# Memory attention: q and k projected by three float32r products in place of one float32 product

## The edit

The weights of q, k and their rotated copies are split once, ahead of the loop, into a high part (rounded to float32r) and a low part (the rest): ScalarE makes the high parts, VectorE and GpSimd the low ones, and VectorE turns the columns of both. A fill's float32 product becomes high x x_high, high x x_low and low x x_high. x is split right after it is copied out of PSUM, a step sooner, since q now needs its parts too. To make room, the scores, the exponentials and some other tiles move into a buffer that is free in this stage.

```diff
-        w_rot = sb("w_rot", [P, 2 * INNER])
+        qk_high, qk_low = sb("qk_high", [P, 2 * INNER], F32R), sb("qk_low", [P, 2 * INNER], F32R)
+        rot_high, rot_low = sb("rot_high", [P, 2 * INNER], F32R), sb("rot_low", [P, 2 * INNER], F32R)
...
-            def fill(bank, weights, column, full):
+            def fill(bank, high, low, column, full):
 
                 for k in range(4):
-                    last = nc.tensor.matmul(front_ps[bank][:, k * P:(k + 1) * P], weights[:, column + k * P:column + (k + 1) * P], xnT[:, :],
-                                            start=(k == 0), stop=True, skip_group_check=True)
+                    out, cols = front_ps[bank][:, k * P:(k + 1) * P], slice(column + k * P, column + (k + 1) * P)
+                    nc.tensor.matmul(out, high[:, cols], x_high[:, :], start=(k == 0), stop=False, skip_group_check=True)
+                    nc.tensor.matmul(out, high[:, cols], x_low[:, :], start=False, stop=False, skip_group_check=True)
+                    last = nc.tensor.matmul(out, low[:, cols], x_high[:, :], start=False, stop=True, skip_group_check=True)
                 last.then_inc(full, 1)
...
                 if half == 0:
-                    pe.wait_ge(s.xnT_ready, f + 1)
+                    wait_alone(pe, s.x_split, at(f, 2, 2), s.passed)
...
             def split_x(f):
-                wait(act, s.v_full, at(f, 2, 0))
                 wait_alone(act, s.xnT_ready, f + 1, s.passed)
                 nc.scalar.copy(x_high[:, :], xnT[:, :]).then_inc(s.x_split, 1)
...
                 soft_exp(w)
                 copy_phi(w)
                 if more:
-                    split_x(w + 1)
                     front(w + 1)
                 back(w)
                 if more:
                     copy_v(w + 1)
                 if more and not (isinstance(w, int) and w == TILES - 2):
                     copy_x(w + 2)
+                    split_x(w + 2)
...
+            pool.wait_ge(s.qk_high_done, 2)
+            nc.gpsimd.tensor_tensor(qk_low[:, INNER:2 * INNER], w_qkv[:, INNER:2 * INNER], qk_high[:, INNER:2 * INNER].bitcast(F32),
+                                    ALU.subtract).then_inc(s.k_low_done, 1)
...
                     back_x(w - 1)
+                if more:
+                    split_x(w + 1)
                 back_u(w, 0)
                 back_u(w, 1)
                 softmax_2(w)
                 back_o(w, 0)
-                if more:
-                    split_x(w + 1)
                 back_o(w, 1)
...
+            dve.wait_ge(s.qk_high_done, 1)
+            nc.vector.tensor_tensor(qk_low[:, 0:INNER], w_qkv[:, 0:INNER], qk_high[:, 0:INNER].bitcast(F32), ALU.subtract).then_inc(s.q_low_done, 1)
             for k in range(2):
                 columns = slice(k * INNER, (k + 1) * INNER)
-                pairs = w_qkv[:, columns].rearrange("p (i two) -> p i two", two=2)
-                turned_w = w_rot[:, columns].rearrange("p (i two) -> p i two", two=2)
-                nc.vector.tensor_scalar(turned_w[:, :, 0], pairs[:, :, 1], -1.0, None, ALU.mult).then_inc(s.w_turned, 1)
-                nc.vector.tensor_copy(turned_w[:, :, 1], pairs[:, :, 0]).then_inc(s.w_turned, 1)
+                dve.wait_ge((s.q_low_done, s.k_low_done)[k], 1)
+                for part, turned_part in ((qk_high, rot_high), (qk_low, rot_low)):
+                    pairs = part[:, columns].bitcast(F32).rearrange("p (i two) -> p i two", two=2)
+                    turned_w = turned_part[:, columns].rearrange("p (i two) -> p i two", two=2)
+                    nc.vector.tensor_scalar(turned_w[:, :, 0], pairs[:, :, 1], -1.0, None, ALU.mult).then_inc(s.w_turned, 1)
+                    nc.vector.tensor_copy(turned_w[:, :, 1], pairs[:, :, 0]).then_inc(s.w_turned, 1)
+                if k == 0:
+                    split_x(0)
```

More of the change, by code:

```diff
@@ L1467, in memory_attention_stage @@
         phi_k, v = sb("phi_k", [P, INNER]), sb("v", [P, INNER])
-        s_sb, e_sb, eT = (sb(n, [P, HEADS, SEG]) for n in ("scores", "exps", "expsT"))
+        s_sb, e_sb, eT = (kept.wide[:, i, :].rearrange("p (h n) -> p h n", n=SEG) for i in (8, 6, 7))
         smax, ssum, srec = (sb(n, [P, HEADS]) for n in ("smax", "ssum", "srec"))
@@ L1471, in memory_attention_stage @@
         rden = sb("rden", [P, 4, 2, 4])
-        held = sb("held", [P, 2, 2, 4, DH])
-        o = sb("o", [P, INNER])
-        oT = sb("oT", [P, PAIRS, P])
+        joined_rows = kept.wide[:, 0:6, :].rearrange("p (i two) d -> p i (two d)", two=2)
+        held = joined_rows[:, 0, :].rearrange("p (a b c d) -> p a b c d", a=2, b=2, c=4)
+        o = joined_rows[:, 1, :]
+        oT = joined_rows[:, 2, :].rearrange("p (k d) -> p k d", d=P)
         front_ps = [ctx.enter_context(nc.psum_tensor(f"m_front{i}", [P, 512], F32)) for i in range(4)]
@@ L1479, in memory_attention_stage @@
                                     "rope_done elu_ready phi_ready phik_full phik_copied scores_read soft_step soft_shift soft_exp pT_ready "
-                                    "back_full back_step held_ready u_ready o_ready mem_done oT_ready x_done w_turned joined x_split v_split")
+                                    "back_full back_step held_ready u_ready o_ready mem_done oT_ready x_done qk_high_done q_low_done k_low_done w_turned joined x_split v_split")
         out_ps = back_ps[:, 2, 0:D]
@@ L1507, in fill_q @@
                 if half == 0:
-                    pe.wait_ge(s.xnT_ready, f + 1)
+                    wait_alone(pe, s.x_split, at(f, 2, 2), s.passed)
                 wait(pe, s.phik_copied, at(f, 2, half - 1))
-                fill(2 * half, w_qkv, 512 * half, s.q_full)
+                fill(2 * half, qk_high, qk_low, 512 * half, s.q_full)
                 wait(pe, s.scores_read, f)
-                fill(2 * half + 1, w_rot, 512 * half, s.q_full)
+                fill(2 * half + 1, rot_high, rot_low, 512 * half, s.q_full)
             def fill_k(f, half):
                 pe.wait_ge(s.q_copied, at(f, 2, half + 1))
-                fill(2 * half, w_qkv, INNER + 512 * half, s.k_full)
+                fill(2 * half, qk_high, qk_low, INNER + 512 * half, s.k_full)
             def fill_k_turned(f, half):
                 pe.wait_ge(s.rot_done, at(f, 4, half + 1))
-                fill(2 * half + 1, w_rot, INNER + 512 * half, s.k_turned_full)
+                fill(2 * half + 1, rot_high, rot_low, INNER + 512 * half, s.k_turned_full)
             def fill_v(f):
-                wait_alone(pe, s.x_split, at(f, 2, 2), s.passed)
                 for half in range(2):
@@ L1633, in _ @@
             turn_x(0)
-            pe.wait_ge(s.w_turned, 2)
+            pe.wait_ge(s.q_low_done, 1)
+            pe.wait_ge(s.w_turned, 4)
             for half in range(2):
                 fill_q(0, half)
-            pe.wait_ge(s.w_turned, 4)
+            pe.wait_ge(s.k_low_done, 1)
+            pe.wait_ge(s.w_turned, 8)
             for half in range(2):
@@ L1720, in tile @@
                     copy_x(w + 2)
+                    split_x(w + 2)
             nc.scalar.activation(beta[:, :], beta_in[:, :], ACT.Sigmoid).then_inc(s.set_up, 1)
-            nc.scalar.copy(v_high[:, :], w_qkv[:, 2 * INNER:3 * INNER]).then_inc(s.v_split, 1)
+            for k in range(2):
+                nc.scalar.copy(qk_high[:, k * INNER:(k + 1) * INNER], w_qkv[:, k * INNER:(k + 1) * INNER]).then_inc(s.qk_high_done, 1)
             copy_x(0)
             split_x(0)
+            nc.scalar.copy(v_high[:, :], w_qkv[:, 2 * INNER:3 * INNER]).then_inc(s.v_split, 1)
             front(0)
@@ L1728, in _ @@
             copy_x(1)
+            split_x(1)
             in_tiles(act, tile)
@@ L1939, in _ @@
             add_back(nc, dve, X, kept.back, 1, kept.back_in[1], s.joined)
-            split_x(0)
             front_rope(0, 0, 0)
```

## What the kernel has to compute

```python
xn = (x - mu) / jnp.sqrt(var + 1e-05) * ln_g + ln_b
q, k, v = jnp.split(xn @ w_qkv, 3, axis=-1)          # 16 heads of 64, INNER = 1024
qr, kr = rope(q, pos), rope(k, pos)                  # t * cos + rot(t) * sin
# for each segment of 32 tokens, with (mem, z) carried on:
scores = jnp.where(mask, qr @ kr.T * SCALE, -jnp.inf)
sdpa = softmax(scores) @ v
mem_out = elu1(q) @ mem / (elu1(q) @ z + 1e-06)
out = beta * mem_out + (1.0 - beta) * sdpa
prev_v = (elu1(k) @ mem) / (elu1(k) @ z)
mem = mem + elu1(k).T @ (v - prev_v);  z = z + elu1(k).sum()
# after the loop: x = x + out @ w_out
```

## Where the time went without the edit

| what | value |
|---|---|
| time, median of 3 runs | 2692.94 us (2687.89 to 2694.4) |
| the profiled execution: its time, its span | 2689.12 us, 2687.3 us |
| TensorE matmul busy, share of the span | 2030.2 us, 76% |
| VectorE busy, share of the span | 1974.4 us, 73% |
| ScalarE busy, GpSimd busy | 1418.4 us, 1073.4 us |
| stretch 340 to 1062 us (memory stage): PE, DVE, ACT, POOL busy | 654.24, 657.91, 330.89, 370.92 us of 722 |
| granted TensorE clock in that stretch | 0.99 |

### Its profile

The page is one execution under the profiler, slowest core; times in us unless marked ns, Lnnn a source line. Parts: engine busy times, 40 slices in busy tenths (PEclk is TensorE's granted clock), DMA queues, the critical chain, the costliest instruction groups (busy, mean ns, idle before and its releaser), DMA issues. The chain is left out here.

```text
span 2687.3 us, 85259 instructions
## 1 busy us (share of the span) xinstructions
PE 2030.2 (76%) x34174; PEld 1643.1 (61%) x34174; DVE 1974.4 (73%) x4641; ACT 1418.4 (53%) x2304; POOL 1073.4 (40%) x929
## 2 busy tenths in 40 slices
PE   3777479999999998668738896764666667768895
PEld 2566468888888887547626896643222234546895
DVE  4777589999999998677764443487999988854443
ACT  1545434444444443345525453255999988745452
POOL 3645535555555553564545464102100000035463
PEclk7789789999999999668958898676555568868997
DMA  5122300000000000012251223002333200021224
GB/s 120 40 86 79 117 3 0 0 0 0 0 0 0 0 0 2 26 57 80 67 154 39 80 77 110 0 0 31 58 53 62 47 1 1 2 86 38 84 77 120
DMA packets 103658, 120.90 MB, mean 45 GB/s; under 512 B 23224, under 2 KB 85288, under 8 KB 102848
## 3 DMA queue, kind: packets, MB, share of 16 engines
q1 hardware_dynamic: 82544, 80.39, 12.4%
q0 software_dynamic: 18176, 37.79, 4.2%
q10 hardware_dynamic: 2768, 0.55, 0.2%
HBM read 60.00 MB, written 46.20 MB: 40 GB/s over the span
## 5 line engine op out<-in xcount | busy, mean ns | idle before, releaser
L2496 DVE CUSTOM_DVE_ANT_0 be_logs<-be_joint,be_logs 128x1024 f32<-128x1024 f32 x256 | 293.3, 1220 | 10.3 <-ACT be_logs L2479 9.2
L2479 ACT ACTIVATE be_logs<-be_joint,b_tiny 128x1024 f32<-128x1024 f32 x256 | 284.2, 1116 | 19.3 <-PE be_joint L2464 11.9
L2464 PE MATMUL be_joint<-be_parts_k,be_parts_q 64*128 64x512 f32 x512 | 202.2, 789 | 109.0 <-DVE be_sums L2496 91.4
L446 POOL DMA_INDIRECT d_pairs<-s_y_tile,s_x_tiles x156 | 178.9, 1147 | 129.7 <-DVE s_y_tile L1386 102.6
L2464 PEld LDWEIGHTS be_joint<-be_parts_k,be_parts_q 64*128 64x128 f32 x512 | 73.6, 285 | 237.5 <-DVE be_sums L2496 216.6
L446 POOL DMA_INDIRECT d_pairs<-g_y_tile,g_x_tiles x156 | 161.1, 1033 | 139.7 <-ACT g_y_tile L884 102.9
L1746 POOL TENSOR_TENSOR m_roped_q<-m_raw_q,kg_xn 128x512 f32<-128x512 f32 x64 | 83.5, 1304 | 285.6 <-ACT m_raw_q L1668 282.3
L559 POOL IOTA s_xn<- 128x32 int32 x2 | 0.5, 254 | 487.1 <-POOLq L63 487.1
L1386 DVE TENSOR_SCALAR s_y_tile<-s_ps_y,s_x_tiles 128x128 f32<-128x128 f32 x156 | 47.6, 347 | 149.0 <-PE s_ps_y L1220 95.9
L1220 PE MATMUL s_ps_y<-s_down,s_a_tile 128*128 x1248 | 151.7, 275 | 0.0
L1220 PEld LDWEIGHTS s_ps_y<-s_down,s_a_tile 128*128 128x128 f32 x1248 | 146.0, 192 | 0.0
(11 more groups left out here) (497 smaller groups left out, 6318.3 us busy)
## 6 DMA issues: line engine op xcount, KB each, us to landing
g_x_tiles<-d_rows SPq DMA_DIRECT2D x78, 132.0 KB
s_x_tiles<-d_rows SPq DMA_DIRECT2D x78, 132.0 KB
d_rows<-d_rows SPq DMA_DIRECT2D x32, 132.0 KB
s_down<-L_ffn_We SPq DMA_DIRECT2D x16, 256.0 KB, 5.3
be_parts_q<-be_high_q SPq DMA_DIRECT2D x64, 64.0 KB, 2.3
be_parts_q<-b_soft_q SPq DMA_DIRECT2D x64, 64.0 KB, 2.3
be_parts_k<-be_high_k SPq DMA_DIRECT2D x60, 64.0 KB, 2.3
be_parts_k<-b_soft_k SPq DMA_DIRECT2D x60, 64.0 KB, 2.3
```

The lines of the kernel that those rows point to most:

```text
L446: nc.gpsimd.indirect_dma_start(out=pairs[:, :], out_offset=bass.IndirectOffsetOnAxis(ap=x_tile[i % LOADS_AHEAD][:, h, D:D + 1].bitcast(U32 ...
L2464: last = nc.tensor.matmul(joint_ps[k % DEPTH][:, a, :], parts[b % 2][0][rows, i * P:(i + 1) * P], parts[b % 2][1][rows, half * 512:(half + ...
L2479: nc.scalar.activation(logs[k % DEPTH][:, :, :], joint_ps[k % DEPTH][:, :, :], ACT.Ln, bias=A.tiny[:, :]).then_inc(s.log_ready, 1)
L2496: nc.vector.tensor_tensor_reduce(out=flat, in0=joint_ps[k % DEPTH][:, :, :].rearrange("p a j -> p (a j)"), in1=flat, scale=1.0, scalar=0.0 ...
```

## Measured

New time over old: 1.0946, so slower.

The changed kernel takes 2946.45 us (median of 10 runs, 2930.21 to 2984.79) against 2692.44 us (10 runs) before: 1.0946 times as long, 95% interval 1.0911 to 1.0981, or 254 us more. Ratios and intervals leave out the executions that lay over 1.5% above the fastest of the same kernel, here the one of 2984.79 us and further down one of 2797.34 us.

What follows compares the result with a forecast made beforehand. The prediction took TensorE and VectorE as nearly full in the memory stage, with TensorE's fills growing: 65 us in 31 tiles, about 3 for preparation and 3 for tile 0, so 2,693 + 71 = 2,764 us, range 2,682 to 2,800.

Steps and rivals of the forecast that it cites:

- What bounds the stage: Memory stage: TensorE busy 21.05, VectorE 21.37 of 23 us; TensorE waits only for VectorE, 0.75 us (o) and 0.33 us (mem).
- The price of a narrow float32r product: Fills at 128 moving columns: weight loads set the pace, 0.111 us each; 12 loads make 1.33 us, 0.44 more.
- The price of a tile: Eight fills add 3.5 us to TensorE; after waits for o and mem are used up, 2.1 us a tile remain.
- waits that fill up: TensorE's waits for VectorE's o (0.75 us) and mem (0.33 us), taken to absorb part of the longer fills.
- The sum: Whole kernel: 65 us in 31 tiles plus preparation and tile 0, 2,693 + 71 = 2,764 us.
- The preparation and tile 0: Ahead of the loop, subtraction and four more turned halves cost VectorE about 3 us; tile 0's own fills about 3.
- The way to the faster side: Fills: loads hide, a product costs a quarter of 0.24 us, a fill 0.72 us; kernel near 2,684 us; faster 0.14.
- The third way: Fills: each narrow product takes 0.22 us like a whole float32 one; tile 13 us longer, kernel near 3,090 us; one in seven.

## Looking back

### Why the prediction was right and where it was wrong

- **What bounds the stage, right, but for one wait.** The prediction took TensorE and VectorE as nearly level and TensorE as the one that would become the limit. In the tiles that nothing disturbs TensorE is busy for 23.48 of 25.00 us, VectorE for 21.10, and TensorE no longer waits for VectorE's o and mem. It had TensorE stand still only for VectorE; before, TensorE also waited for GpSimd's rotated k, 15.1 us in 28 passes through the loop, and in the changed kernel with its reloads gone (its loop pushed back by 96 instructions that do no work) 24.2 us.
- **The price of a narrow float32r product, right.** Forecast: weight loads set the pace, 0.111 us each, so 12 loads make a fill of 1.33 us in place of 0.89. Loads followed each other every 0.11 us. With two of every three products cut to 64 columns, a fill took 1.36 us, with all columns 1.39.
- **The price of a tile, right.** Forecast 2.1 us more, from 3.5 us more work of TensorE less 1.4 us of waits that fill up; undisturbed tiles grew from 22.84 to 25.0 us, by 2.2. Over 28 passes, with the reloads gone, TensorE's busy time grew by 3.2 us a tile and its idle time shrank by 1.0.
- **The sum, wrong: this is the step that failed.** "2.1 us a tile, 65 us in 31 tiles" gave every tile the same price and counted TensorE's work alone; the 64 instructions that the products add to its loop were left out. 12 of the last 28 tiles took 34.7 to 46.9 us. In these, TensorE stands still at the head of its loop for up to 3.7 us at a time while packets of code arrive, and then runs part of the way at half the clock. The reloads cost about 180 us, as the next point shows.
- **The main cause of the measured outcome, shown:** TensorE's loop of 1621 instructions was loaded again as it ran, and the place where it lay in the stream decided that. There it touched eight blocks of 16 KB of code by the count of its instructions. Pushing it back by 96 instructions, so that it touched seven, with no work changed, took the kernel from 1.0946 to 1.0277 times the time before; a push of 24, still eight blocks, left it at 1.1019. The old kernel with its loop of 1557 instructions pushed onto eight blocks became 1.026 times as long, with nothing of the change in it. Of the 254 us, the products and the preparation are thus about 74 us (2754.62 - 2680.43) and the place of the loop about 180. That eight blocks are one too many, and not that the loop started close to the end of a block, is argued and not shown.
- **How the 180 us come about.** Over 28 passes through the loop, the reloading kernel took 163 us longer than the one pushed back by 96: TensorE stood still for 91 us more, and was busy for 72 us more with the same work. The busy part is the clock, 0.89 against 1.00 on average. Tiles differ: in one of 36.25 us, 11.2 more than its neighbour, 7.4 us are more standing still and 3.8 more busy time; in one of 46.85 us, 5.0 and 16.8.
- **The preparation and tile 0, too small.** Forecast 6 us: 3 for VectorE's longer preparation, 3 for the fills of tile 0. With the reloads gone the first three tiles took 93.1 us in place of 83.1, the first of them at a clock of 0.55 against 0.74. Ahead of them, from VectorE's first addition to the first rounding of x, 11.5 us passed in place of 5.7: VectorE waited 5.55 us for GpSimd's part of the first normalisation, before 1.09, as GpSimd now makes the low parts of k's weights first. With 63 us in 28 inner tiles that makes some 79 us, where 74 were measured; the two profiles are from different chips.
- **The rivals.** The way to the faster side, hidden loads, did not come: the loads pace the fills. The third way, a product as dear as a whole float32 one and 13 us a tile, gave 3,090 us, nearer to the measured time than the forecast, but for a reason that is not there. The range ended at 2,800 us because every way in it priced the products alone.

### What to carry to other kernels

Before adding instructions to the body of a loop, count them and look at where the loop lies in its engine's stream: here 64 more on top of 1557 cost more through reloaded code than through their work, and 96 idle instructions ahead of the loop took that back. Packets of the queue "instruction" inside a loop, and waits for "issue" at its first line, are the sign. And at 128 moving columns three float32r products cost 12 loads where float32 had 8, half as much again, since each load takes its 0.11 us with 128 or with 64 columns behind it; with 512 columns the products of this kernel follow each other every 0.24 us.

### What the runs showed of the hardware that was not expected

A loop on eight blocks was not reloaded in every pass, but when it was, it came whole: nine packets of 16 KB in each of 12 of 28 passes, none in the others; why some passes are spared is open. Blocks behind the second one mostly arrived in time; a pause near the end of the loop, at the projection, came 9 times from 420 to 1040 us and took up to 2.7 us. The Trainium skill's page "Runtime: NRT & Kernel Launch", section "Instruction fetch mechanics", speaks of a window of two pages; here seven blocks stayed in place from tile to tile (no packet from 420 to 1040 us), so for TensorE the measurement decides. The 128 KiB and 16 KiB that it states would make room for eight blocks, by an estimate from that page; the loops on eight were reloaded.

In a single run with fewer moving columns at the same pace of loads, the granted clock was 0.66 from 420 to 1040 us although TensorE stood still for less than 1 us of the 620; with all columns it was 1.00. That kernel, with less work in the array, took 3028.71 us against 2754.62. Why its clock fell is open.
